# Projections and shifts made once and split from an SBUF copy, x2 spread over more steps

## The chip, the cores and the metric

One NeuronCore of one Trainium2 chip runs the whole program. The metric is the device time of one execution in microseconds; before the change it is 4831.68, the median of three runs (4823.97 to 4832.94). Engines are named as in the profile: PE (TensorE), ACT (ScalarE), DVE (VectorE), POOL (GpSimd) and SP (SyncE, which issues the DMAs here).

## The reference, cut to what matters

The input x is 32 images of 64 channels and 56x56 pixels. A first stage runs two 3x3 convolutions on signs, each with a batch norm, and adds x. The second stage is attention over all 3136 pixels of an image.

```
x2 = x + bn(conv(sign(bn(conv(sign(x))))))
q, k, v = Wq x2 + bq, Wk x2 + bk, Wv x2 + bv      # q, k: 8 channels, v: 64
att = softmax over m of (q[:, n] . k[:, m])        # 3136 x 3136 for each image
out = gamma * (sum over m of v[:, m] att[n, m]) + x2
```

## The kernel before

Two images at a time form a pair, one on the upper and one on the lower 64 partitions; there are 16 pairs. The convolutions come first, for all images; their second result is kept in DRAM as float16. The change lies in the attention stage.

**Steps.** The queries of an image are cut into 7 chunks of 448, the keys into 25 blocks of 128. One step is one block of keys against one chunk of queries, so a pair has 175 steps. PE does three things in a step: `score` (L668, scores of this step into PSUM), `tile` (L653, scores of 46 steps ahead, of which only the maximum is wanted) and `weigh` (L685, values times the probabilities of 18 steps ago). ACT takes the exponential of the scores (L832) and DVE the maximum of the tile (L940). POOL adds up the probabilities of blocks 0 to 15 of a chunk (L536, 15 additions a chunk), and a z task (L640) at step 5 of the next chunk, counted in 25, sums over partitions; ACT copies its result out (L816).

**Ring.** Scores, tiles and all tasks take turns in a ring of three PSUM slots. A turn waits until the turn three places before has been read: a score by its exponential, a tile by its maximum, a task by ACT's copy (`free`, `taken`). The order is fixed when the program is built (`all_turns`); every engine walks through the same steps and does its part of each task at the step where the task stands.

**Splitting into three parts.** Scores are made of bf16 operands. To keep precision, q and k are split into three bf16 parts: high, middle and low. A `unit` task projects 4 or 3 chunks of x2 to q and k with fp32 matmuls (L601). It has three turns. The first ends in ACT's copy to the high part (L784). The second projects again, subtracts the high part on PE with a matmul by minus the identity (L607), and ACT copies the middle part; the third projects again, subtracts both and gives the low part. Each pair makes the two units of the next pair, at steps 45, 48, 51 and 60, 63, 65. SP then writes the parts to DRAM (`parts_to_dram`) and reads them back in the order of the scores' rows (`parts_from_dram`, step 70).

**Shifts.** The maximum of each query, negated (`negate`, L948), goes into the scores as three more rows. A `shift` task turns at most 8 columns into rows by a transpose (L622) and splits them the same way: three turns, two to three steps apart, with L626 for the subtraction and L800 for ACT's copy. SP sends them through DRAM into the query operand (`shifts`). There are seven shift tasks a pair, one for each chunk.

**x2.** DVE makes x2 of the next pair in seven operations (`add_norm`, L933), each of 128x448 with two operands in SBUF: the convolution in float16 and x in float32, which is overwritten. They stand at steps 27, 29, 31 to 39. The first waits for the last chunk of x (L460), which is loaded once the result of the pair before has been stored. At the end of a chunk DVE also does `combine` (L962), `scale` (L967, step 24 of 25) and `result` (L972, one step later); scale and result read two operands in SBUF as well.

**SP** is one queue in order of program. At each step it issues what is due there, and each issue first waits for the semaphores that its data need.

Of the kernel before, what the change touches and what calls it, by code (L numbers as in the profile page):

```python
# [7 lines left out]
PAIRS = IMAGES // 2  # L8
# [65 lines left out]
FIRST_SHIFT = [29, 32, 35]  # L74
# [20 lines left out]
def stream_tasks(s):  # L95

    out = []
    for c in range(CHUNKS):
        z = BLOCKS * (c + 1) - 1 + Z_LAG
        out += [("z", c, 0, 0)] if z == s else []  # L100
        out += [("z", c, 0, -1)] if z - STEPS == s else []
        for t, step in enumerate(SHIFT_STEPS[c]):
            out += [("shift", c, t, 0)] if step == s else []
            out += [("shift", c, t, 1)] if step + STEPS == s and s < STEPS else []
    for g in range(len(GROUPS)):
        out += [("unit", g, t, 1) for t in range(SPLITS) if UNIT_STEPS[g][t] == s]
    out += [("v", g, 0, 1) for g in range(V_GROUPS) if V_STEPS[g] == s]
    out += [("v", g, 0, 0) for g in range(V_GROUPS) if V_STEPS[g] - STEPS == s]
# [12 lines left out]
def tasks_at(p, s):  # L121

    out = []
    for kind, n, t, d in stream_tasks(s):
        if 0 <= p + d < PAIRS and (d >= 0 or s < STEPS):
            out.append((kind, p + d, n, t))
    return out


def all_turns():  # L130

    turns = [("unit", 0, g, t) for g in range(len(GROUPS)) for t in range(SPLITS)]
    for m in range(LEAD):
        turns.append(("tile", 0, m, 0))
        turns += [("v", 0, FIRST_V.index(m), 0)] if m in FIRST_V else []
        turns += [("shift", 0, 0, FIRST_SHIFT.index(m))] if m in FIRST_SHIFT else []
    for p in range(PAIRS):
        for s in range(STEPS if p < PAIRS - 1 else STEPS + TAIL):
            if s < STEPS:
                turns.append(("score", p, s, 0))  # L140
                q, m = divmod(STEPS * p + s + LEAD, STEPS)
                turns += [("tile", q, m, 0)] if q < PAIRS else []
# [11 lines left out]
def build(nc, x, w_a, w_b, w_qk, w_v, cols, ident_in, half_in, out, shift_dram, parts_dram, conv_dram, z_dram, inv_dram):  # L154
# [3 lines left out]
    with ExitStack() as ctx:  # L158
# [28 lines left out]
        parts = [sb(f"part{i}", [128, CW], bf16) for i in range(3)]  # L187
        z_in4 = sb("z_in4", [CW // 4, 4, 4])
# [7 lines left out]
        minus = sb("minus", [128, 128], bf16)  # L196
# [58 lines left out]
        minus_ready = sem("minus_ready")  # L255
# [45 lines left out]
        def slot_of(kind, p, n, part=0):  # L301
            return TURN_OF[kind, p, n, part] % RING

        def task_bank(kind, p, n, part=0):
            return ring[slot_of(kind, p, n, part)][:, 0, :]

        def taken(kind, p, n, part=0):

            return TASK_OF[kind, p, n, part] + 1
# [40 lines left out]
        def x2_chunk(s):  # L350
            return X2_STEPS.index(s) if s in X2_STEPS else None

        @block.sync
        def _(sp):
# [107 lines left out]
            def body(p, carry, prep):  # L462
                for s in steps_of(prep):
# [16 lines left out]
                    for kind, q, n, part in tasks_at(p, s - 2) if s > 1 else []:  # L480
                        if kind == "unit" and part == SPLITS - 1:
                            parts_to_dram(q, n)
                        elif kind == "shift" and part == SPLITS - 1:
# [580 lines left out]
```

## Time and profile before

| | |
|---|---|
| median of three runs | 4831.68 us |
| profiled execution | 4830.72 us |
| its span | 4828.8 us |
| granted PE clock, mean | 0.981 |
| PE busy | 4552.8 us, 94% |
| DVE busy | 3561.1 us, 74% |
| POOL busy | 3560.0 us, 74% |
| ACT busy | 3137.4 us, 65% |

The table says which engine is busy, not which one sets the time. For that the timeline is read by steps: start times of one line, one after the other, give the length of a step or a chunk, and a figure in brackets at the end of a row is the idle time of that engine just before it, with what ended it. A row that ends in x4 or x8 has merged so many instructions of one line. Times in the timeline count from the start of the span. PEclk is the granted clock of PE as a share of 2.4 GHz.

### The profile page before, as it was taken

What the parts mean: (1) busy time and instruction counts of PE and PEld (TensorE: products, weight loads), DVE (VectorE), ACT (ScalarE), POOL (GpSimd) and SP (SyncE); (2) the same over time, 40 slices, a digit from 0 to 9 for tenths busy, and PEclk for the clock granted to TensorE, in tenths of its full rate; (3) what the DMA queues carried; (4) which work ended last, traced back from release to release, by engine and by line L of the source; (5) the groups of instructions that cost most, each with busy time, mean ns of one, the idle gap of its engine ahead of it and who ended that gap; (6) DMA issues with size and microseconds to landing.
All of it is one profiled execution on the core that took longest, in us unless ns stands there. A gap on an engine that the chain in (4) does not pass through costs nothing.

```text
span 4828.8 us, 126623 instructions
## 1 busy us (share of the span) xinstructions
PE 4552.8 (94%) x54552; PEld 1737.3 (36%) x54552; DVE 3561.1 (74%) x3905; ACT 3137.4 (65%) x3810; POOL 3560.0 (74%) x1698
## 2 busy tenths in 40 slices
PE   7877999999999999999999999999999999999999
PEld 5552333333333333333333333333333333333333
DVE  3558777878777777777777777777777777777783
ACT  7863666656666665666666565666666665666665
POOL 0005787878788787878878787778878787887887
PEclk9986999999999999999999999999999999999999
DMA  8650101011010101011010101101010101101000
GB/s 263 177 154 11 40 22 41 23 30 31 25 36 20 41 20 41 20 29 32 20 41 22 39 22 31 32 24 38 20 41 20 40 21 29 32 20 29 16 16 17
DMA packets 182510, 195.87 MB, mean 41 GB/s; under 512 B 96224, under 2 KB 171328, under 8 KB 179648
## 3 DMA queue, kind: packets, MB, share of 16 engines
q1 hardware_dynamic: 181952, 187.78, 15.6%
q8 instruction: 429, 7.03, 0.6%
q14 instruction: 129, 1.06, 0.1%
HBM read 110.64 MB, written 49.99 MB: 33 GB/s over the span
## 4 chain that ended last, share of the span: by engine, by line
PE 70%; DVE 12%; ACT 7%; issue 6%; DMA 4%; POOL 0%; SPq 0%; ACTq 0%; POOLq 0%; DVEq 0%
PE bank L685 32%; PE ring L653 11%; PE ring L640 10%; PE ring L668 9%; DVE maxes L940 7%; ACT big L832 3%; DMA xbuf<-in_x 2%; DVE xbuf L933 2%; PE ring L616 2%; PE ring L622 2%; PE ring L601 2%; DVE sums L967 1%; DVE xbuf L972 1%; ACT qk L739 1%; ACT values L739 1%
## 5 line engine op out<-in xcount | busy, mean ns | idle before, releaser
L940 DVE TENSOR_REDUCE maxes<-ring 128x2 f32<-128x896 f32 x2800 | 3021.1, 1090 | 976.8 <-PE ring L653 886.6
L536 POOL TENSOR_TENSOR sums<-sums,big 128x896 f32<-128x896 f32 x1568 | 3309.6, 2111 | 183.0 <-ACT big L832 63.6
L832 ACT ACTIVATE big<-ring 128x896 f32<-128x896 f32 (+1 forms) x2800 | 2564.2, 916 | 713.2 <-PE ring L668 675.6
L685 PE MATMUL bank<-big,values 64*64 64x448 f32 x22400 | 2585.9, 536 | 13.0 <-DVE sums L962 13.0
L653 PE MATMUL ring<-qk 48*64 48x448 bf16 x11200 | 1049.8, 366 | 94.8 <-DVE maxes L940 63.2
L668 PE MATMUL ring<-qk 51*64 51x448 bf16 x11200 | 1030.2, 358 | 61.6 <-DVE maxes L940 49.3
L685 PEld LDWEIGHTS bank<-big,values 64*64 64x64 f32 x22400 | 802.3, 134 | 231.2 <-DVE sums L962 35.2
L536 POOL TENSOR_TENSOR sums<-big 128x896 f32<-128x896 f32 x112 | 233.9, 2088 | 741.9 <-ACT big L832 741.9
L653 PEld LDWEIGHTS ring<-qk 48*64 48x64 bf16 x11200 | 319.3, 104 | 1010.9 <-ACT big L832 872.5
L668 PEld LDWEIGHTS ring<-qk 51*64 51x64 bf16 x11200 | 320.3, 104 | 861.9 <-DVE maxes L940 447.0
L640 PE MATMUL ring<-big,ones 128*32 128x448 f32 x4032 | 466.6, 562 | 0.0
L816 ACT ACTIVATE big<-ring 128x448 f32<-128x448 f32 x112 | 60.8, 543 | 479.0 <-PE ring L640 479.0
L514 POOL MEMSET qk<- 128x3200 bf16 x2 | 5.5, 2766 | 323.1 <-DVEq L918 323.1
L640 PEld LDWEIGHTS ring<-big,ones 128*32 128x32 f32 x4032 | 138.4, 114 | 238.4 <-issue 238.4
L800 ACT ACTIVATE shift<-ring 8x128 bf16<-8x128 f32 (+1 forms) x336 | 89.5, 266 | 198.4 <-PE ring L626 125.1
L881 DVE BATCH_NORM_STATS2 values<-big 128x6 f32<-128x448 f16 x160 | 88.2, 613 | 162.0 <-ACT big L745 161.9
L933 DVE SCALAR_TENSOR_TENSOR xbuf<-big,small,xbuf 128x448 f32<-128x448 f16 x112 | 175.7, 1573 | 26.6 <-DMA xbuf<-in_x 26.4
L622 PE MATMUL ring<-ident,neg 128*8 128x128 f32 (+1 forms) x672 | 130.6, 277 | 23.0 <-DVE maxes L940 21.1
L784 ACT ACTIVATE part<-ring,small 128x448 bf16<-128x448 f32 (+1 forms) x96 | 60.6, 632 | 127.3 <-PE ring L607 85.3
L616 PEld LDWEIGHTS ring<-wv,xbuf 128*128 128x128 f32 (+1 forms) x800 | 99.3, 194 | 80.3 <-DVE maxes L940 69.7
L622 PEld LDWEIGHTS ring<-ident,neg 128*8 128x8 f32 (+1 forms) x672 | 32.1, 86 | 260.7 <-DVE maxes L940 224.0
L616 PE MATMUL ring<-wv,xbuf 128*128 128x128 f32 (+1 forms) x800 | 122.0, 295 | 3.1 <-DVE maxes L940 3.1
(83 smaller groups left out, 1596.7 us busy)
## 6 DMA issues: line engine op xcount, KB each, us to landing
xbuf<-in_x SPq DMA_DIRECT2D x18, 1568.0 KB, 11.4
big<-inverse_rows SPq DMA_DIRECT2D x224, 112.0 KB, 2.9
out<-xbuf SPq DMA_DIRECT2D x112, 224.0 KB, 2.0
xbuf<-in_x SPq DMA_DIRECT2D x98, 224.0 KB, 2.5
conv_rows<-big SPq DMA_DIRECT2D x16, 784.0 KB, 5.6
big<-conv_rows SPq DMA_DIRECT2D x15, 784.0 KB, 4.3
qk<-part_rows SPq DMA_DIRECT2D x96, 98.0 KB
sums<-sums SPq DMA_DIRECT2D x22, 413.2 KB, 4.1
```

Source lines behind the costliest of these rows:

```text
L536: nc.gpsimd.tensor_tensor(acc, sl[0] if n == 0 else acc, sl[-1], ALU.add).then_inc(pool_added, 1)
L601: m = nc.tensor.matmul(misc[32 * i:32 * i + 32, 0:CW], wqk[:, 0:32], xbuf[:, par, c * CW:(c + 1) * CW], start=True, stop=(part == 0))
L616: m = nc.tensor.matmul(misc[0:rows, 128 * g:128 * g + 128], xbuf[:, par, 128 * j:128 * j + rows], wv[:, :], start=True, stop=True)
L622: m = nc.tensor.matmul(misc[0:k, 0:128], neg[:, 0:k], ident[:, :], start=True, stop=(part == 0))
L640: m = nc.tensor.matmul(misc[32 * i:32 * i + 32, 0:CW], ones[:, 0:32], source[b], start=(k < 2), stop=(k >= len(sources) - 2))
L653: t = nc.tensor.matmul(ring[slot][h:h + 64, b, 0:CW], qT[parity(p)][lo:lo + TERM_ROWS, 128 * j + h:128 * j + h + 64], kT[parity(p)][lo:lo ...
L668: m = nc.tensor.matmul(ring[slot][h:h + 64, b, 0:CW], kT[par][lo:lo + SCORE_ROWS, 128 * j + h:128 * j + h + 64], qT[par][lo:lo + SCORE_ROW ...
L685: m = nc.tensor.matmul(banks[h][CH * b:CH * b + CH, 0:CW], v[parity(p)][keys, j, CH * b:CH * b + CH], probs[keys, j, b, :], start=(j == 0) ...
L739: nc.scalar.activation(signs[g % SIGN_SLOTS][lo:lo + CH, i, 1:1 + SIDE, 1:1 + SIDE], rows, ACT.Sign, bias=bias[lo:lo + CH], scale=part_sca ...
L832: nc.scalar.activation(slot(j, rows), ring[slot_of("score", p, s)][0:rows, :, 0:CW], ACT.Exp).then_inc(exp_done, 1)
L933: nc.vector.scalar_tensor_tensor(xs, src, S("scale_b"), xs, ALU.mult, ALU.add).then_inc(x2_ready, 1)
L940: nc.vector.tensor_reduce(maxes[0:rows, :, j, c], ring[slot][0:rows, :, 0:CW], AX, ALU.max).then_inc(reduced, 1)
```

## The change

Each projection and each transpose is done once, in one turn. ACT makes two copies from PSUM: the high part in bf16 and the whole in float32 into SBUF (`unit_rest`, `shift_rest`). POOL subtracts the high part from the copy, ACT makes the middle part of it some steps later (`UNIT_MID`, `SHIFT_MID`), and POOL subtracts that and writes the low part. POOL's parts are placed behind given additions of its own stream (`UNIT_BEHIND`, `SHIFT_BEHIND`: pair ahead, chunk, addition of the first and of the second part). SP sends the parts off `UNIT_OUT` or `SHIFT_OUT` steps behind the turn. The seven x2 operations stay on DVE and move to other steps. The constant `minus` and its matmuls go.

```
-X2_STEPS = [27, 29, 31, 33, 35, 37, 39]
+X2_STEPS = [28, 36, 46, 52, 64, 72, 77]
-UNIT_STEPS = [(45, 48, 51), (60, 63, 65)]
-PARTS_STEP = 70
+UNIT_STEPS = [58, 83]
-SHIFT_STEPS = [(-16, -13, -11), (7, 9, 11), (33, 36, 38), (53, 56, 58), (83, 86, 88), (108, 111, 113), (133, 136, 138)]
+SHIFT_STEPS = [-16, 7, 33, 53, 83, 108, 133]
+UNIT_MID, UNIT_OUT = 6, 13
+SHIFT_MID, SHIFT_OUT = 5, 9
+PARTS_STEP = UNIT_STEPS[-1] + UNIT_OUT + 2
+UNIT_BEHIND = [(1, 2, 5, 9), (1, 3, 5, 9)]
+SHIFT_BEHIND = [(1, 6, 4, 6), (0, 0, 3, 5), (0, 1, 4, 6), (0, 2, 1, 3), (0, 3, 4, 6), (0, 4, 4, 6), (0, 5, 4, 6)]
...
+        def tasks_before(p, s, kind, lag):
+            out = []
+            for at_pair, at_step in ((p, s - lag), (p - 1, s - lag + STEPS)):
+                if at_pair >= 0 and 0 <= at_step and (at_pair == p or at_step < STEPS):
+                    out += [(q, n) for k, q, n in tasks_at(at_pair, at_step) if k == kind]
+            return out
...
             def parts_to_dram(p, g):
-                for t in range(SPLITS):
-                    sp.wait_ge(misc_taken, taken("unit", p, g, t))
+                for t, (ready, value) in enumerate([(misc_taken, taken("unit", p, g)), (unit_mid, at(p, 2, g + 1)),
+                                                    (unit_low, at(p, 2, g + 1))]):
+                    sp.wait_ge(ready, value)
...
             def shifts(p, c):
-                sp.wait_ge(misc_taken, taken("shift", p, c, SPLITS - 1))
+                sp.wait_ge(misc_taken, taken("shift", p, c))
+                sp.wait_ge(shift_mid, at(p, CHUNKS, c + 1))
+                sp.wait_ge(shift_low, at(p, CHUNKS, c + 1))
...
+            def unit_part(p, g, second):
+                n = group_rows(g)
+                if not second:
+                    pool.wait_ge(misc_taken, taken("unit", p, g))
+                    nc.gpsimd.tensor_tensor(unit_rest[0:n, :], unit_rest[0:n, :], parts[0][0:n, :], ALU.subtract)\
+                        .then_inc(unit_less_high, 1)
+                else:
+                    pool.wait_ge(unit_less_high, at(p, 2, g + 1))
+                    pool.wait_ge(unit_mid, at(p, 2, g + 1))
+                    nc.gpsimd.tensor_tensor(parts[2][0:n, :], unit_rest[0:n, :], parts[1][0:n, :], ALU.subtract)\
+                        .then_inc(unit_low, 1)
+
+            def shift_part(p, c, second):
...
             def body(p, carry, prep):
...
                         nc.gpsimd.tensor_tensor(acc, sl[0] if n == 0 else acc, sl[-1], ALU.add).then_inc(pool_added, 1)
+                        for g, (d, chunk, once, twice) in enumerate(UNIT_BEHIND):
+                            if (c, n) in ((chunk, once), (chunk, twice)) and p + d < PAIRS:
+                                unit_part(nxt(p, d), g, n == twice)
+                        for k, (d, chunk, once, twice) in enumerate(SHIFT_BEHIND):
+                            if (c, n) in ((chunk, once), (chunk, twice)) and p + d < PAIRS:
+                                shift_part(nxt(p, d), k, n == twice)
...
                     for i, c in enumerate(range(lo, hi)):
                         m = nc.tensor.matmul(misc[32 * i:32 * i + 32, 0:CW], wqk[:, 0:32], xbuf[:, par, c * CW:(c + 1) * CW],
-                                             start=True, stop=(part == 0))
-                    for t in range(part):
-                        m = nc.tensor.matmul(misc[0:rows, 0:CW], minus[0:rows, 0:rows], parts[t][0:rows, :],
-                                             start=False, stop=(t == part - 1))
+                                             start=True, stop=True)
...
-                    m = nc.tensor.matmul(misc[0:k, 0:128], neg[:, 0:k], ident[:, :], start=True, stop=(part == 0))
-                    for t in range(part):
-                        m = nc.tensor.matmul(misc[0:k, 0:128], minus[0:k, 0:k], shift[0:k, t, :],
-                                             start=False, stop=(t == part - 1))
-                    m.then_inc(turned, 1)
+                    nc.tensor.matmul(misc[0:k, 0:128], neg[:, 0:k], ident[:, :], start=True, stop=True).then_inc(turned, 1)
...
-            def take_unit(p, g, t):
+            def take_unit(p, g):
...
-                nc.scalar.activation(parts[t][0:n, :], misc[0:n, 0:CW], ACT.Identity, bias=S("qk_bias")[0:n], scale=1.0)\
+                nc.scalar.activation(parts[0][0:n, :], misc[0:n, 0:CW], ACT.Identity, bias=S("qk_bias")[0:n], scale=1.0)
+                nc.scalar.activation(unit_rest[0:n, :], misc[0:n, 0:CW], ACT.Identity, bias=S("qk_bias")[0:n], scale=1.0)\
                     .then_inc(misc_taken, 1)
+
+            def mid_unit(p, g):
+                n = group_rows(g)
+                act.wait_ge(unit_less_high, at(p, 2, g + 1))
+                nc.scalar.activation(parts[1][0:n, :], unit_rest[0:n, :], ACT.Copy).then_inc(unit_mid, 1)
...
```

`shift_part`, the new `take_shift` and `mid_shift` do the same with `shift` and `shift_rest` for at most 8 rows of 128. ACT does its middle parts behind the exponential and the tasks of the step that is UNIT_MID or SHIFT_MID behind the turn.

## Rows read from the trace of the kernel before

**Rows 1.** The page's first part, PE of the whole span.

```profile
PE 4552.8 (94%) x54552; PEld 1737.3 (36%) x54552; DVE 3561.1 (74%) x3905; ACT 3137.4 (65%) x3810; POOL 3560.0 (74%) x1698
```

**Rows 2.** ACT timeline, L816: start us, us, engine, line, op, [idle before <-releaser].

```profile
1800.84 0.54 ACT L816 ACTIVATE big<-ring 128x448 f32<-128x448 f32 x1 [4.01 <-PE ring L640]
...
1841.34 0.54 ACT L816 ACTIVATE big<-ring 128x448 f32<-128x448 f32 x1 [5.63 <-PE ring L640]
...
1889.49 0.54 ACT L816 ACTIVATE big<-ring 128x448 f32<-128x448 f32 x1 [4.01 <-PE ring L640]
...
1930.16 0.54 ACT L816 ACTIVATE big<-ring 128x448 f32<-128x448 f32 x1 [4.01 <-PE ring L640]
...
1966.95 0.54 ACT L816 ACTIVATE big<-ring 128x448 f32<-128x448 f32 x1 [4.02 <-PE ring L640]
```

**Rows 3.** PE timeline, pair 5, steps 110 to 114, scores.

```profile
1972.05 0.36 PE L668 MATMUL ring<-qk 51*64 51x448 bf16 x4
...
1973.25 0.36 PE L668 MATMUL ring<-qk 51*64 51x448 bf16 x4
...
1974.95 0.38 PE L668 MATMUL ring<-qk 51*64 51x448 bf16 x4
...
1976.11 0.36 PE L668 MATMUL ring<-qk 51*64 51x448 bf16 x4
...
1977.94 0.38 PE L668 MATMUL ring<-qk 51*64 51x448 bf16 x4
```

**Rows 4.** PE timeline, pair 5, steps 48 to 52, scores.

```profile
1872.42 0.36 PE L668 MATMUL ring<-qk 51*64 51x448 bf16 x4
...
1877.40 0.36 PE L668 MATMUL ring<-qk 51*64 51x448 bf16 x4
...
1880.01 0.38 PE L668 MATMUL ring<-qk 51*64 51x448 bf16 x4
```

**Rows 5.** PE timeline, pair 5, behind the first and the third x2.

```profile
1834.36 0.38 PE L668 MATMUL ring<-qk 51*64 51x448 bf16 x4 [2.12 <-DVE maxes L940]
...
1846.47 0.39 PE L622 MATMUL ring<-ident,neg 128*8 128x128 f32 x2 [1.45 <-DVE maxes L940]
```

**Rows 6.** Windows: stretch, its us, busy us of PE to POOL, PEclk, DMA share, GB/s.

```profile
1835.00:1840.00 5.00, 5.00 (x40) 1.37 (x36) 1.89 (x3) 0.71 (x1) 4.84 (x3) 0.66 0.00 0
```

**Rows 7.** ACT timeline, pair 5, around a shift copy and a unit copy.

```profile
1970.98 0.27 ACT L800 ACTIVATE shift<-ring 6x128 bf16<-6x128 f32 x1 [0.33 <-PE ring L622]
...
1972.46 0.92 ACT L832 ACTIVATE big<-ring 128x896 f32<-128x896 f32 x1 [0.23 <-PE ring L668]
...
1897.58 0.63 ACT L784 ACTIVATE part<-ring,small 96x448 bf16<-96x448 f32 x1 [0.99 <-PE ring L601]
...
1898.11 1.83 ACT L832 ACTIVATE big<-ring 128x896 f32<-128x896 f32 x2
```

**Rows 8.** DVE timeline, pair 5, the first, third and fourth x2 (L933).

```profile
1832.10 1.20 DVE L933 SCALAR_TENSOR_TENSOR xbuf<-big,small,xbuf 128x448 f32<-128x448 f16 x1 [1.61 <-DMA xbuf<-in_x]
...
1842.96 2.45 DVE L933 SCALAR_TENSOR_TENSOR xbuf<-big,small,xbuf 128x448 f32<-128x448 f16 x1
...
1847.33 0.67 DVE L933 SCALAR_TENSOR_TENSOR xbuf<-big,small,xbuf 128x448 f32<-128x448 f16 x1
```

**Rows 9.** POOL timeline, the addition beside the third x2.

```profile
1842.84 2.09 POOL L536 TENSOR_TENSOR sums<-sums,big 128x896 f32<-128x896 f32 x1 [2.84 <-ACT big L832]
```

**Rows 10.** POOL timeline, the end of one chunk and the start of the next.

```profile
1960.27 30.30 POOL L536 TENSOR_TENSOR sums<-sums,big 128x896 f32<-128x896 f32 x14
...
1994.89 2.09 POOL L536 TENSOR_TENSOR sums<-big 128x896 f32<-128x896 f32 x1 [4.32 <-ACT big L832]
```

**Rows 11.** DVE timeline, scale and result of the same chunk.

```profile
1991.56 0.67 DVE L967 SCALAR_TENSOR_TENSOR sums<-sums,col,big 128x448 f32<-128x448 f32 x1
...
1993.15 0.67 DVE L972 SCALAR_TENSOR_TENSOR xbuf<-sums,small,xbuf 128x448 f32<-128x448 f32 x1
```

**Rows 12.** Line L972: count, duration ns min/median/max, first and last start us.

```profile
L972 DVE SCALAR_TENSOR_TENSOR xbuf<-sums,small,xbuf x112: 665/675/2414, 495.9 to 4825.6; 128x448 f32<-128x448 f32 x112
```

More of the change, by code:

```diff
@@ L99, in stream_tasks @@
         z = BLOCKS * (c + 1) - 1 + Z_LAG
[L100 to L108, printed above, removed]
-    return out
-assert all(SHIFT_STEPS[c][0] >= max_step(SHIFT_LAST[c]) + 2 for c in range(CHUNKS))
-assert FIRST_SHIFT[0] > SHIFT_LAST[0] and len(FIRST_V) == sum(s < STEPS for s in V_STEPS)
+        out += [("z", c, 0)] if z == s else []
+        out += [("z", c, -1)] if z - STEPS == s else []
+        out += [("shift", c, 0)] if SHIFT_STEPS[c] == s else []
+        out += [("shift", c, 1)] if SHIFT_STEPS[c] + STEPS == s and s < STEPS else []
+    out += [("unit", g, 1) for g in range(len(GROUPS)) if UNIT_STEPS[g] == s]
+    out += [("v", g, 1) for g in range(V_GROUPS) if V_STEPS[g] == s]
+    out += [("v", g, 0) for g in range(V_GROUPS) if V_STEPS[g] - STEPS == s]
+    return out
+assert all(SHIFT_STEPS[c] >= max_step(SHIFT_LAST[c]) + 2 for c in range(CHUNKS))
+assert FIRST_SHIFT > SHIFT_LAST[0] and len(FIRST_V) == sum(s < STEPS for s in V_STEPS)
 def chunk_end(s, lag):
@@ L123, in tasks_at @@
     out = []
-    for kind, n, t, d in stream_tasks(s):
+    for kind, n, d in stream_tasks(s):
         if 0 <= p + d < PAIRS and (d >= 0 or s < STEPS):
-            out.append((kind, p + d, n, t))
+            out.append((kind, p + d, n))
     return out
 def all_turns():
-    turns = [("unit", 0, g, t) for g in range(len(GROUPS)) for t in range(SPLITS)]
+    turns = [("unit", 0, g) for g in range(len(GROUPS))]
     for m in range(LEAD):
-        turns.append(("tile", 0, m, 0))
-        turns += [("v", 0, FIRST_V.index(m), 0)] if m in FIRST_V else []
-        turns += [("shift", 0, 0, FIRST_SHIFT.index(m))] if m in FIRST_SHIFT else []
+        turns.append(("tile", 0, m))
+        turns += [("v", 0, FIRST_V.index(m))] if m in FIRST_V else []
+        turns += [("shift", 0, 0)] if m == FIRST_SHIFT else []
     for p in range(PAIRS):
@@ L139, in all_turns @@
             if s < STEPS:
-                turns.append(("score", p, s, 0))
+                turns.append(("score", p, s))
                 q, m = divmod(STEPS * p + s + LEAD, STEPS)
-                turns += [("tile", q, m, 0)] if q < PAIRS else []
+                turns += [("tile", q, m)] if q < PAIRS else []
             turns += tasks_at(p, s)
@@ L299, in parity, with slot_of, task_bank, taken @@
             return p % 2
[L301 to L309, printed above, removed]
+        def slot_of(kind, p, n):
+            return TURN_OF[kind, p, n] % RING
+        def task_bank(kind, p, n):
+            return ring[slot_of(kind, p, n)][:, 0, :]
+        def taken(kind, p, n):
+            return TASK_OF[kind, p, n] + 1
         def acc_of(p, c):
@@ L479, in body @@
                         inverse_from_dram(*at_z)
[L480 to L483, printed above, removed]
-                            shifts(q, n)
+                    for q, g in tasks_before(p, s, "unit", UNIT_OUT):
+                        parts_to_dram(q, g)
+                    for q, c in tasks_before(p, s, "shift", SHIFT_OUT):
+                        shifts(q, c)
                     if prep and s == PARTS_STEP:
@@ L577, in _, with free @@
             pe.wait_ge(folded, 1)
-            def free(kind, p, n, part=0):
-                turn = TURN_OF[kind, p, n, part] - RING
+            def free(kind, p, n):
+                turn = TURN_OF[kind, p, n] - RING
                 if turn < 0:
                     return
-                old, q, k, t = TURNS[turn]
+                old, q, k = TURNS[turn]
                 if old == "score":
@@ L696, in body @@
                         weigh(*back(p, s - PV_LAG), s >= STEPS)
-                    for kind, q, n, part in tasks_at(p, s):
-                        task(kind, q, n, part)
+                    for kind, q, n in tasks_at(p, s):
+                        task(kind, q, n)
             first = 0
@@ L703, in _ @@
             for g in range(len(GROUPS)):
-                for t in range(SPLITS):
-                    task("unit", first, g, t)
+                task("unit", first, g)
             for m in range(LEAD):
@@ L848, in body @@
                             take_z(q, n)
+                    for q, g in tasks_before(p, s, "unit", UNIT_MID):
+                        mid_unit(q, g)
+                    for q, c in tasks_before(p, s, "shift", SHIFT_MID):
+                        mid_shift(q, c)
             first = 0
```

97 lines of the change are left out of this document (61 added, 36 removed).

## The prediction

> **What bounds the kernel now.** I read the engine totals first: PE is busy for 94% of the span [rows 1], so a change shows where it takes time from PE or makes PE wait. Nearly all of the span is attention, 16 pairs of 7 chunks of 25 steps, so I next read the ACT timeline for the copy of z (L816), one per chunk, as a ruler [rows 2]. A plain chunk takes 1966.95 - 1930.16 = 36.79 us; the stretch from step 5 to 30 takes 40.50, that from 30 to 55 takes 48.15 and that from 55 to 80 takes 40.67. So 3.71 + 11.36 + 3.88 = 18.95 us of each pair are extra, and they lie where x2 and the unit turns stand. The same copies repeat within 0.1 us in pairs 1 to 12, so one pair stands for all.
>
> Then the PE timeline, step by step. The start of a score (L668) to the next is one step. Plain ones take 1.20 (1972.05 to 1973.25) and 1.16 (1974.95 to 1976.11), mean 1.18. The step that holds a second shift turn takes 1974.95 - 1973.25 = 1.70, that with a third 1977.94 - 1976.11 = 1.83 [rows 3]. So these two turns cost 0.52 + 0.65 = 1.17 us a chunk. A second unit turn, with the two steps that settle behind it, takes 1877.40 - 1872.42 = 4.98 against 3 x 1.18, so 1.44; the third takes 2.61 - 1.18 = 1.43 [rows 4].
>
> The x2 operations stop PE through DVE. PE sits 2.12 us behind the first and 1.45 behind the third of a pair [rows 5], since a tile's PSUM slot comes free only behind its maximum on DVE. After the 2.12 the granted clock falls: 0.66 in 1835 to 1840 [rows 6], so part of it at 1.2 of the two levels 1.2 and 2.4 GHz, which draws out the z matmuls of step 30. Of the 18.95 us the three turns of the second unit group are 3.88 and those of the first 1.2 + 1.44 + 1.43 = 4.07 (1.2: the first turn, 3.88 less two of about 1.35). That leaves 18.95 - 7.95 = 11.0 us a pair to x2, clock included.
>
> **The change, for one inner pair.**
> *Shift turns.* 14 of 21 go, each with its transpose (L622), its subtracting matmuls (L626) and its ring slot: 7 x 1.17 = 8.2 us less. ACT keeps three copies a chunk: two run back to back at the one turn, one five steps later. A copy takes 0.27 and ACT idles 0.23 a step [rows 7], so I put them at nothing; without that cover it would be 0.2 each, 1.4 us.
>
> *Unit turns.* Four of six go: 1.44 + 1.43 and 3.88 - 1.2 = 2.68, together 5.5 us. Two things come back. ACT now copies twice in a row: the copy starts at 1897.58 and the next exponential 0.53 later with no gap [rows 7], so it is late already, and a second copy delays it and the tile behind it by another 0.53: 2 x 0.53. The middle part, six steps on, is an ACT copy from SBUF for which no row stands; between 0 (hidden in the gap) and 0.63, I take 0.53 - 0.23 = 0.3 each. Net -5.5 + 1.1 + 0.6 = -3.8.
>
> *x2.* Seven operations of one kind. How long one takes depends on GpSimd: the one at 1842.96 took 2.45 us and ended at 1845.41, 0.48 after GpSimd's addition, which ran from 1842.84 for 2.09; the one at 1847.33 took 0.67 [rows 8, 9]. So an x2 waits for the addition that is under way and then needs 0.48. If it falls at any time of a 2.17 us cycle it takes between 0.67 and 2.57, mean 1.5. PE is late by less: the 2.45 gave a gap of 1.45 on PE [rows 5, 8], so with its overlap of 0.08 some 0.9 is slack; that one stood right behind a z, where DVE has caught up, so elsewhere I take 0.7. Spaced, each costs 1.5 - 0.08 - 0.7 = 0.7: 4.9 a pair. Those of steps 52 and 77 stand two steps behind scale and result on DVE and find the slack used: 0.4 each more. The first waited 1.61 for its load [rows 8]; moved one step, 0.4 to 0.6 is left. Sum 6.3, against 11.0: -4.7. From both sides: all at 0.67 cost under 1, all at 2.57 cost 13.
>
> *GpSimd and what it blocks.* It gets four subtractions of 128x448 or 96x448 a pair and fourteen of at most 8x128. The nearest row is its 128x896 addition, 2.09 us; by columns I take 1.05 and 0.3, and 2.09 is the upper bound of each. That is 8.4 us a pair. It has 4.32 us idle in front of each plain chunk [rows 10], more in the others, so it keeps up. But that idle time is what lets DVE's scale (L967) and result (L972) pass: they read two SBUF operands as x2 does, stand at 1991.56 and 1993.15, and take 0.67 because GpSimd ended its chunk at 1960.27 + 30.30 = 1990.57 and began the next at 1994.89 [rows 10, 11]. The longest L972 of the trace took 2.41 [rows 12]. After the change GpSimd's fifth operation of a chunk is followed by a wait for the shift's copy: the turn's copy ends at 1971.25 and GpSimd would be there at 1960.27 + 4 x 2.17 = 1968.95 [rows 7, 10], so it idles 2.5 us there, about 0.9 for the middle part, and spends 0.6 on the two subtractions. Its chunk then ends some 4 us later, while the chunk gets 1.2 shorter: the gap is used up, and scale and result start against running additions in every plain chunk. By the phase worked out from these rows the two cost 0.65 together in a chunk with the shift at its eighth step, and nearly 2 where that is one step off; spread evenly 1.66. They are the last on DVE before the tile that PE already waits for, so PE pays it all. I take 1.3 in five chunks and 0.4 in chunks 1 and 2, which stay longer: +7.3. Bounds: 0 and 7 x 3.6 = 25 (both 2.5, less 1.35).
>
> The Trainium skill, "SBUF — State Buffer", section "Who interferes with whom", says that a VectorE instruction with two SBUF inputs and a GpSimd instruction that reads SBUF exclude each other, and that the one issued first holds the pair throughout. Rows 8, 9 and 12 agree. By that rule the work moved to GpSimd isn't free for DVE, though the two share no data.
>
> *New waits.* ACT's middle copy waits for GpSimd's first subtraction, and queued behind it are the exponentials on which PE's tiles wait; GpSimd does that part as soon as the turn's copy lands, three steps ahead of the shift's middle and about two of the unit's, so nothing; if it were late, PE would pay it one to one. Behind GpSimd's own waits stand its additions, which the z matmuls want about five steps into the next chunk; ending 0.5 to 2 us into it they are in time.
>
> *What else moves.* SP's part stores go from steps 53 and 67 to 71 and 96, parts_from_dram from 70 to 98, conv_to_sbuf from 41 to 79. The first tile needs the parts at step 129, 31 steps or 37 us on; x2 needs conv at 28 of the next pair. SP waits there for GpSimd's last part; behind it are only stores with spare steps. Shift rows leave two steps later (92 for 90) and are wanted at 100. The prologue trades three short PE turns for GpSimd's two operations and stays within 2 us. At nothing; if the shift rows came late, a chunk would begin later by the excess.
>
> **The sum.** -8.2 - 3.8 - 4.7 + 7.3 = -9.4 a pair, times 15 = -141; the last pair, with the shifts but no x2 or unit, makes about nothing. The profiled execution took 4830.7 (span 4828.8 and 1.9 around it), 1 below the median of 4831.7. So 4690.
>
> **The rivals.**
> 1. *Scale and result stay free.* If GpSimd still ends before them, +7.3 falls away: -16.7 x 15 = -250, 4580. For it: 4.32 us of gap now. Against: the wait for the shift's copy alone takes 2.5. Chance 0.14.
> 2. *Spacing gives nothing.* Each x2 finds an addition at its start, its load wait returns, and the clock still falls at step 30: x2 stays at 11. Then -4.7 x 15 = -70, 4760. For it: the third x2 stood alone behind a z and still held PE for 1.45 [rows 5, 8]. Against: by the phase only some of them meet an addition that has just begun, and between operations lie five to twelve steps in which DVE catches up. Chance 0.14.
> 3. *Slower: GpSimd without a gap blocks scale and result for a whole addition, chunk after chunk.* The waits tie GpSimd to the steps, so the phase repeats; at the worst phase 3.6 x 7 = 25 a pair, net 25 - 16.7 = +8.5, 4960. It decides from 16.7 / 7 = 2.4 us a chunk on. For it: L972 at 2.41 exists. Against: both would have to start just behind the start of an addition, and they are 1.6 us apart in a cycle of 2.17. Chance 0.08, with milder forms between.
>
> **How the numbers follow.** My forecast 4690 has 0.6, with its own range of 4630 to 4750; rivals as above, the rest between. The range of 4575 to 4795 takes in the first two and most bounds of x2; it leaves out the third and the far ends. About 0.2% is what a measurement tells from no change, here 10 us. Faster 0.88, same 0.04, slower 0.08.
>
> **What would show it.** In the profile after: L601 a third as often, L607 and L626 gone; plain chunks by the z copies near 36.8 - 1.2 + 1.3, so little changed; the stretch from 30 to 55 down from 48 to about 40; L967 and L972 with means of 1.0 to 1.5 where they had 0.68; x2 at a mean near 1.5; GpSimd's idle time moved from the head of a chunk to behind its fifth and seventh operation; no clock fall at step 30. I'm wrong if plain chunks fall to 35.6 (rival 1), if the two stretches with x2 stay above 45 (rival 2), or if plain chunks lengthen (rival 3).

## The result, and the profile after

The changed kernel takes 4784.34 us (median of 4, 4780.16 to 4789.82) where the kernel before took 4831.77 in the same session: a ratio of 0.9906, 95% interval 0.9889 to 0.9923. It is 47 us faster; 141 were forecast. The sign and the range held, the size did not: a third of the gain came. The profiled execution took 4782.8, with a span of 4780.7 against 4828.8.

The page's first part, answering [rows 1]:

```profile
PE 4348.8 (91%) x53224; PEld 1678.8 (35%) x53224; DVE 3727.7 (78%) x3905; ACT 3100.2 (65%) x3809; POOL 3752.2 (78%) x1986
```

PE has 204 us less work, yet the span lost only 48: PE now waits more, and DVE and GpSimd are both busier. The ruler of [rows 2], the ACT timeline of pair 5 for the copy of z (now L880), says where:

```profile
1784.97 0.54 ACT L880 ACTIVATE big<-ring 128x448 f32<-128x448 f32 x1 [4.01 <-PE ring L691]
...
1824.26 0.54 ACT L880 ACTIVATE big<-ring 128x448 f32<-128x448 f32 x1 [5.83 <-PE ring L691]
...
1865.80 0.54 ACT L880 ACTIVATE big<-ring 128x448 f32<-128x448 f32 x1 [3.94 <-PE ring L691]
...
1907.72 0.54 ACT L880 ACTIVATE big<-ring 128x448 f32<-128x448 f32 x1 [3.94 <-PE ring L691]
...
1946.54 0.54 ACT L880 ACTIVATE big<-ring 128x448 f32<-128x448 f32 x1 [4.01 <-PE ring L691]
...
1983.01 0.54 ACT L880 ACTIVATE big<-ring 128x448 f32<-128x448 f32 x1 [3.94 <-PE ring L691]
```

The stretch from step 30 to 55 fell from 48.15 to 1865.80 - 1824.26, thus to 41.54. From 55 to 80 it is 41.92 where it was 40.67, from 80 to 105 it is 38.82 where it was 36.79: x2 and the second unit turn moved there. A plain chunk takes 36.47 for 36.79, though its shift turns did give their time back, as the scores of steps 110 to 114 on the PE timeline show, answering [rows 3]:

```profile
1951.63 0.36 PE L719 MATMUL ring<-qk 51*64 51x448 bf16 x4
1952.83 0.36 PE L719 MATMUL ring<-qk 51*64 51x448 bf16 x4
1953.98 0.36 PE L719 MATMUL ring<-qk 51*64 51x448 bf16 x4
1955.18 0.36 PE L719 MATMUL ring<-qk 51*64 51x448 bf16 x4
1956.33 0.36 PE L719 MATMUL ring<-qk 51*64 51x448 bf16 x4
```

Four steps take 4.70 where they took 5.89: 1.19 less a chunk (1.17 forecast). So a plain chunk lost 0.9 elsewhere. The POOL timeline of such a chunk, answering [rows 10], holds the cause:

```profile
1938.52 2.09 POOL L585 TENSOR_TENSOR sums<-big 128x896 f32<-128x896 f32 x1
1940.69 8.62 POOL L585 TENSOR_TENSOR sums<-sums,big 128x896 f32<-128x896 f32 x4
1951.07 0.42 POOL L566 TENSOR_TENSOR shift_rest<-shift_rest,shift 6x128 f32<-6x128 f32 x1 [1.76 <-ACT shift_rest L859]
1951.45 4.24 POOL L585 TENSOR_TENSOR sums<-sums,big 128x896 f32<-128x896 f32 x2
1956.84 0.42 POOL L571 TENSOR_TENSOR shift<-shift_rest,shift 6x128 bf16<-6x128 f32 x1 [1.14 <-ACT shift L864]
1957.23 17.79 POOL L585 TENSOR_TENSOR sums<-sums,big 128x896 f32<-128x896 f32 x8
1974.98 2.08 POOL L585 TENSOR_TENSOR sums<-big 128x896 f32<-128x896 f32 x1
```

GpSimd idles 1.76 us behind its fifth operation and 1.14 behind its seventh, waiting for ACT's copies, and starts the next chunk at 1974.98 without a pause: the gap of 4.32 is gone. Groups of lines (count | busy, mean ns of one | idle before), answering [rows 12] and its neighbours:

```profile
L566 POOL TENSOR_TENSOR shift_rest<-shift_rest,shift 8x128 f32<-8x128 f32 (+1 forms) x112 | 52.8, 471 | 281.3 <-ACT shift_rest L859 281.3
L571 POOL TENSOR_TENSOR shift<-shift_rest,shift 8x128 bf16<-8x128 f32 (+1 forms) x112 | 46.9, 418 | 266.2 <-ACT shift L864 266.2
L1001 DVE SCALAR_TENSOR_TENSOR xbuf<-big,small,xbuf 128x448 f32<-128x448 f16 x112 | 194.9, 1745 | 9.4 <-DMA xbuf<-in_x 9.2 <-DVE small L1067 0.2
L1040 DVE SCALAR_TENSOR_TENSOR xbuf<-sums,small,xbuf 128x448 f32<-128x448 f32 x112 | 169.3, 1511 | 0.1
L1035 DVE SCALAR_TENSOR_TENSOR sums<-sums,col,big 128x448 f32<-128x448 f32 x112 | 142.6, 1273 | 1.3 <-DMA big<-inverse_rows 1.2
```

GpSimd waits 547 us in all for shift copies, 4.9 a chunk. Scale (L1035) has a mean of 1.27 and the result (L1040) one of 1.51, both 0.67 or 0.68 before at the median; x2 (L1001) got longer on the mean, 1.75, though its operations stand apart. Scale and result on the DVE timeline, answering [rows 11], and below them the addition that GpSimd runs beside the result:

```profile
1932.65 1.55 DVE L1035 SCALAR_TENSOR_TENSOR sums<-sums,col,big 128x448 f32<-128x448 f32 x1
1934.12 1.08 DVE L1008 TENSOR_REDUCE maxes<-ring 128x2 f32<-128x896 f32 x1
1935.12 1.50 DVE L1040 SCALAR_TENSOR_TENSOR xbuf<-sums,small,xbuf 128x448 f32<-128x448 f32 x1
```

```profile
1933.80 2.35 POOL L585 TENSOR_TENSOR sums<-sums,big 128x896 f32<-128x896 f32 x1
```

The addition ends at 1936.15, the result at 1936.62: 0.47 later, as [rows 8, 9] had it for an x2. PE waits for the maximum that stands behind the result on DVE, as its next score shows (PE timeline):

```profile
1937.68 0.38 PE L719 MATMUL ring<-qk 51*64 51x448 bf16 x4 [1.10 <-DVE maxes L1008]
```

That the result starts 1.32 behind the addition's start is no chance, as the runs show below.

### The profile page after: what moved, and what is told of

Read it like the earlier page. It is cut to its first block, busy times and chain, and to the rows that moved or that the text cites. A ratio compares the mean times of both kernels' runs of the same rounds, so it can differ in the third digit from the quotient of the medians.

```text
span 4780.7 us, 124159 instructions
## 1 busy us (share of the span) xinstructions
PE 4348.8 (91%) x53224; PEld 1678.8 (35%) x53224; DVE 3727.7 (78%) x3905; ACT 3100.2 (65%) x3809; POOL 3752.2 (78%) x1986
## 4 chain that ended last, share of the span: by engine, by line
PE 65%; DVE 18%; ACT 6%; issue 6%; DMA 4%; POOL 1%; SPq 0%; ACTq 0%; POOLq 0%; DVEq 0%
PE bank L736 31%; PE ring L704 11%; PE ring L691 9%; PE ring L719 9%; DVE maxes L1008 8%; DVE xbuf L1001 3%; DVE sums L1035 3%; DVE xbuf L1040 3%; DMA xbuf<-in_x 2%; PE ring L673 2%; ACT big L896 2%; ACT qk L789 1%; ACT sums L789 1%; PE ring L615 1%; ACT values L789 1%
## 5 line engine op out<-in xcount | busy, mean ns | idle before, releaser
L585 POOL TENSOR_TENSOR sums<-sums,big 128x896 f32<-128x896 f32 x1568 | 3352.4, 2138 | 105.0 <-ACT big L896 5.3
L691 PE MATMUL ring<-big,ones 128*32 128x448 f32 x4032 | 444.8, 542 | 0.0
L880 ACT ACTIVATE big<-ring 128x448 f32<-128x448 f32 x112 | 61.0, 544 | 488.3 <-PE ring L691 488.3
L566 POOL TENSOR_TENSOR shift_rest<-shift_rest,shift 8x128 f32<-8x128 f32 (+1 forms) x112 | 52.8, 471 | 281.3 <-ACT shift_rest L859 281.3
L571 POOL TENSOR_TENSOR shift<-shift_rest,shift 8x128 bf16<-8x128 f32 (+1 forms) x112 | 46.9, 418 | 266.2 <-ACT shift L864 266.2
L1001 DVE SCALAR_TENSOR_TENSOR xbuf<-big,small,xbuf 128x448 f32<-128x448 f16 x112 | 194.9, 1745 | 9.4 <-DMA xbuf<-in_x 9.2
L1040 DVE SCALAR_TENSOR_TENSOR xbuf<-sums,small,xbuf 128x448 f32<-128x448 f32 x112 | 169.3, 1511 | 0.1
L1035 DVE SCALAR_TENSOR_TENSOR sums<-sums,col,big 128x448 f32<-128x448 f32 x112 | 142.6, 1273 | 1.3 <-DMA big<-inverse_rows 1.2
L691 PE MATMUL ring<-sums,ones 128*32 128x448 f32 x448 | 106.7, 554 | 31.4 <-DVE maxes L1008 24.8
```

What stands on the lines that cost most here:

```text
L585: nc.gpsimd.tensor_tensor(acc, sl[0] if n == 0 else acc, sl[-1], ALU.add).then_inc(pool_added, 1)
L691: m = nc.tensor.matmul(misc[32 * i:32 * i + 32, 0:CW], ones[:, 0:32], source[b], start=(k < 2), stop=(k >= len(sources) - 2))
L1001: nc.vector.scalar_tensor_tensor(xs, src, S("scale_b"), xs, ALU.mult, ALU.add).then_inc(x2_ready, 1)
L1035: nc.vector.scalar_tensor_tensor(weighted, weighted, C("gamma"), inv_z, ALU.mult, ALU.mult).then_inc(scaled, 1)
L1040: nc.vector.scalar_tensor_tensor(xs, weighted, S("gbv"), xs, ALU.add, ALU.add).then_inc(chunk_done, 1)
```

## The experiments

In the order in which they settled something. Ratios are to the kernel before, timed beside each.

**e1: the split without GpSimd's part.**

```
-  pool: unit_part / shift_part calls behind UNIT_BEHIND, SHIFT_BEHIND
-  act.wait_ge(shift_less_high, ...)
+  act.wait_ge(misc_taken, taken("shift", p, n))
-  activation(shift[0:k, 1, :], shift_rest[0:k, :], Copy)
+  activation(shift[0:k, 1, :], shift_rest[0:k, :], Copy, scale=0.0)
```

> The kernel after without GpSimd's 18 subtractions a pair and the waits on them; the middle parts are written as zero times the copy and the low parts stay zero, so the scores have bf16 operands alone. ACT's copies, PE's turns and the x2 steps stay. Theory A (GpSimd's additions shut out DVE's operations with two SBUF operands, and the subtractions with their waits use up the idle time in which scale and result used to pass): GpSimd idles about 3 us in front of a plain chunk again, L967 and L972 return to 0.67 us from means of 1.27 and 1.51, step 1 of a chunk falls from 2.42 to about 1.5, a plain chunk from 36.5 to about 35.6, and the time falls by some 11 us a pair to 4600 to 4640 us. Rival B (PE is now faster, so DVE's unchanged work is simply late; the longer operations only show the queue): the two operations stay above 1 us and the time falls by less than 30 us, 4755 or more.

4534.61 us, ratio 0.9384 (0.937 to 0.9398): 250 below the changed kernel, and below what was expected. The groups of x2, scale and result:

```profile
L993 DVE SCALAR_TENSOR_TENSOR xbuf<-big,small,xbuf 128x448 f32<-128x448 f16 x112 | 107.6, 965 | 11.5 <-DMA xbuf<-in_x 11.3 <-DVE small L1059 0.2
L1027 DVE SCALAR_TENSOR_TENSOR sums<-sums,col,big 128x448 f32<-128x448 f32 x112 | 84.9, 758 | 0.9 <-DMA big<-inverse_rows 0.8
L1032 DVE SCALAR_TENSOR_TENSOR xbuf<-sums,small,xbuf 128x448 f32<-128x448 f32 x112 | 78.6, 702 | 0.1
```

With GpSimd's subtractions and their waits gone, all three are short and a gap of at least 3.0 us stands at the heads of the chunks (in front of GpSimd's first addition) again. GpSimd's part costs 250 us, though it does only some 166 us of subtracting (the four groups) on an engine with idle time.

**e2 and e3: each half of the change alone.** e2 is the kernel before with the new x2 steps:

```
-X2_STEPS = [27, 29, 31, 33, 35, 37, 39]
+X2_STEPS = [28, 36, 46, 52, 64, 72, 77]
-UNIT_STEPS = [(45, 48, 51), (60, 63, 65)]
+UNIT_STEPS = [(58, 61, 64), (83, 86, 89)]
-PARTS_STEP = 70
+PARTS_STEP = 94
```

> The kernel before with the x2 steps of after, and with the unit turns moved behind them (58, 61, 64 and 83, 86, 89, the parts read back at 94) because the first unit needs four x2 chunks; splitting stays on PE. Theory A: GpSimd keeps its gap, L967 and L972 stay at 0.68; spacing takes x2 from 11 us of stall a pair to 6 to 8, since each still waits for the addition under way: 4770 to 4800 us. Rival C (the spacing is what made the change faster, and the split gave nothing or lost): 4785 or less, as fast as the kernel after or faster. Rival D (spacing gives nothing, as PE waits for each operation wherever it stands): within 10 us of 4832.

4721.20, ratio 0.9768 (0.9754 to 0.9783). e3 is the changed kernel with the old x2 steps, thus the split alone:

```
-X2_STEPS = [28, 36, 46, 52, 64, 72, 77]
+X2_STEPS = [27, 29, 31, 33, 35, 37, 39]
```

> The kernel after with x2 back at steps 27, 29, ... 39; all else as after. Theory A: without a gap on GpSimd the x2 operations cost about 10 us a pair in either place (10.1 read from the steps of after, 11.0 from before), so the time rises by little, 4785 to 4815 us. Rival C (spacing is the gain): 4830 to 4860 us.

4730.99, ratio 0.9794 (0.9777 to 0.981). Spacing alone gives 111 us, the split alone 101, both together 47. The groups of x2, e2 and then e3:

```profile
L933 DVE SCALAR_TENSOR_TENSOR xbuf<-big,small,xbuf 128x448 f32<-128x448 f16 x112 | 126.2, 1131 | 10.8 <-DMA xbuf<-in_x 10.5 <-DVE small L999 0.2
```

```profile
L1001 DVE SCALAR_TENSOR_TENSOR xbuf<-big,small,xbuf 128x448 f32<-128x448 f16 x112 | 101.3, 909 | 24.0 <-DMA xbuf<-in_x 23.7 <-DVE small L1067 0.2
```

The same seven steps cost a mean of 1.13 beside GpSimd's old pattern and 1.75 beside its new one; the old burst, 1.57 before, costs 0.91 beside the new one, because it falls into GpSimd's new waits (steps 30.8 to 34.1 and 38.4 to 39.0 of pair 5). My expectation for e3 missed that: I had the burst stay expensive. An x2 has no cost of its own; it has one for its place in GpSimd's pattern, and the split shifts that pattern.

**e5: the shift parts later, so that GpSimd need not wait.**

```
-SHIFT_BEHIND = [(1, 6, 4, 6), (0, 0, 3, 5), (0, 1, 4, 6), (0, 2, 1, 3), ...
+SHIFT_BEHIND = [(1, 6, 6, 9), (0, 0, 6, 9), (0, 1, 6, 9), (0, 2, 3, 6), ...
```

> The kernel after with the shift's two subtractions placed later among GpSimd's additions: behind the seventh and the tenth operation (the fourth and the seventh in chunk 2), where the copies that they wait for are long there. The work stays, the waits go (in the trace of after GpSimd idles 281 and 266 us in front of the two, some 34 us a pair). Theory A in the form that waits are the larger half: GpSimd's idle time returns to the head of a chunk, about 2 us of it in a plain one; L1040's mean falls from 1.51 towards 0.7 to 1.0, L1035 keeps some of its wait, the stall at step 1 shrinks, and the time falls by 50 to 120 us, to 4665 to 4735. Rival W (the work alone fills the gap, waits merely sit in time that is free anyway): within 20 us of 4784.

4611.03, ratio 0.9551 (0.9534 to 0.9568): 173 faster than the changed kernel, more than expected. Its POOL timeline, the heads of two chunks and the shift parts between:

```profile
1905.27 2.09 POOL L585 TENSOR_TENSOR sums<-big 128x896 f32<-128x896 f32 x1 [3.10 <-ACT big L896]
...
1920.35 0.42 POOL L566 TENSOR_TENSOR shift_rest<-shift_rest,shift 8x128 f32<-8x128 f32 x1
...
1927.13 0.42 POOL L571 TENSOR_TENSOR shift<-shift_rest,shift 8x128 bf16<-8x128 f32 x1
...
1941.32 2.09 POOL L585 TENSOR_TENSOR sums<-big 128x896 f32<-128x896 f32 x1 [3.04 <-ACT big L896]
```

No wait in front of a part, and 3 us idle at six of the seven heads. The result's mean falls to 0.82, scale's to 1.11, x2's to 1.07. So of e1's 250 us the waits are the larger share: 173 come back with every subtraction still on GpSimd. These 173 hold, besides the waits, whatever the new places of the additions do to scale, result and x2; no run parts the two.

**e7 and e8: the gap of the kernel before filled**, by two additions in SBUF (e7) or five memsets (e8) behind each chunk's last addition.

```
+  for f in range(2):
+      nc.gpsimd.tensor_tensor(scratch[:, :], acc, acc, ALU.add) ...  # e7
+  for f in range(5):
+      nc.gpsimd.memset(scratch[:, :], 0.0) ...                      # e8
```

> The kernel before, with GpSimd's idle 4.33 us in front of each chunk filled by two additions of 128x896 of its own sum into a scratch tile that nobody reads (2.17 us each). Nothing else changes. Theory A: scale and result meet them and take about 1.6 and 1.2 us where they took 0.68, PE waits at step 0 and 1, and the time rises by 1 to 1.7 us a chunk, 110 to 190 us, to 4940 to 5020. Rival (an engine whose sum nobody waits for costs nothing): within 10 us of 4832.

> The kernel before, with the same idle time filled by five memsets of the scratch tile, 128x896 each, which write SBUF and read nothing; about as long in total as the two additions. Theory A with the rule that it is GpSimd's reads that shut out a second SBUF operand of DVE: scale and result stay at 0.68 and the time within 15 us of 4832. Rival F (any GpSimd instruction shuts DVE out, or the longer GpSimd stream delays the next chunk): 4900 or more, as with the additions.

e7 takes 4871.24 (ratio 1.0083, 1.0068 to 1.0098), e8 4858.33 (1.0055, 1.004 to 1.007). GpSimd's filling and the result of one chunk (POOL, then DVE timeline), for e7:

```profile
2000.75 3.70 POOL L541 TENSOR_TENSOR scratch<-sums 128x896 f32<-128x896 f32 x2
```

```profile
2003.84 1.10 DVE L978 SCALAR_TENSOR_TENSOR xbuf<-sums,small,xbuf 128x448 f32<-128x448 f32 x1
```

and for e8:

```profile
1999.10 4.45 POOL L540 MEMSET scratch<- 128x896 f32 x5
```

```profile
2001.59 0.67 DVE L977 SCALAR_TENSOR_TENSOR xbuf<-sums,small,xbuf 128x448 f32<-128x448 f32 x1
```

Beside additions, which read, the result ends at 2004.94, 0.49 behind the filling's end at 2004.45; beside memsets, which only write, it keeps its 0.67 and plain chunks stay at 36.79. So a busy GpSimd is not the price, one that reads SBUF is. The Trainium skill, "SBUF — State Buffer", section "Who interferes with whom", says the same of writes: a VectorE instruction with two SBUF inputs is held up by GpSimd's reads and not by its writes alone. e7 cost 39 us where 110 to 190 were expected, since in five of the seven chunks the result met only the last 0.61 of a filling and in two it met none; and the first x2, which the fillings move too, fell from 1.24 to 0.76 at the median. e8 was expected within 15 of 4832; its 26 come from the first x2, 1.24 to 2.13 at the median, which the shifted additions now meet.

**e6: x2 in two or three at a time behind z**, where PE has 5.4 us of z matmuls to do and needs no tile.

```
-X2_STEPS = [28, 36, 46, 52, 64, 72, 77]
+X2_STEPS = [30, 30, 55, 55, 55, 80, 80]
```

> The kernel after with x2 at steps 30 (two), 55 (three) and 80 (two), that is behind the last maximum before a z task, during which DVE idles 4.06 us in a plain chunk. Splitting and GpSimd's waits stay. Theory A: an x2 costs PE what it is late beyond DVE's slack, so two of about 1.7 us vanish behind a z and three leave 1 to 2 us; from 10.1 us a pair to about 2, and the time falls to 4650 to 4690. Rival E (PE's waits are not x2's doing but GpSimd's): within 20 us of 4784.

4636.78, ratio 0.9596 (0.9582 to 0.961). Its x2 group:

```profile
L1001 DVE SCALAR_TENSOR_TENSOR xbuf<-big,small,xbuf 128x448 f32<-128x448 f16 x112 | 231.7, 2114 | 0.4 <-DVE small L1067 0.2 <-DMA xbuf<-in_x 0.2
```

x2 is longer than ever, 2.11, and the kernel 147 us faster: DVE's time counts only where PE's next tile waits for it. Scale and result stayed at 1.21 and 1.51. The same steps in the kernel before (e11, unit turns as in e2):

> The kernel before (splitting on PE, GpSimd with additions alone) with x2 behind z at 30, 30, 55, 55, 55, 80, 80 and the unit turns at 58, 61, 64 and 83, 86, 89. Theory A: the cost of x2 goes from 11 us a pair to 1 or 2, 15 x 9.5 = 142 us: 4680 to 4710, a little below the 4721 of spacing alone. The distance to the kernel with both edits is then what the split is worth when GpSimd's work stays out of DVE's way: by the turns, 8.2 + 3.8 a pair, about 180 us less what scale and result still wait.

4700.28, ratio 0.9738 (0.9722 to 0.9754). So the same place is good with either pattern, where the spaced steps were good with one.

**e9: e5 and e6 together, and e10: scale and result both a step later on top.**

> The kernel after with both single edits that helped: the shift's subtractions later among the additions, and x2 at 30, 30, 55, 55, 55, 80, 80 behind the last maximum before z. Theory A: the first edit already lowered what x2 costs (mean 1.07 us, some 5.5 us of stall a pair left by the steps), so the gains overlap: 15 x 4.5 = 68 us below 4611, 4520 to 4560. Rival S (two separate losses, simply added): 4784 - 173 - 147 = 4464.

> As the kernel with both edits, with scale and result one step later each. With the shift's subtractions late, GpSimd idles from 24.5 to 26.7 of each chunk's steps, and scale at 24.1 starts just ahead of that. Theory A: one step later both fall into the idle time, their means go to 0.7, and the 4.5 us a pair above the old 0.3 at steps 0 and 1 go: 50 to 70 us below the kernel with both edits. Rival: result now meets the next chunk's first addition and takes 2.5; no gain, or slower.

e9 takes 4572.36 (ratio 0.9476, 0.9456 to 0.9496): the two gains of 173 and 147 overlap, since e5 had also made x2 cheap; 212 is left. The third x2 at step 55 costs 1.4 a pair. e10 takes 4581.78 (0.9489, 0.9475 to 0.9504), no gain: five chunks lose what they still paid, but in the two behind the unit parts scale and result, which moved together, still meet additions and pay more (scale 1.86 and 2.40 where it took 0.83 and 1.38).

**e4: one addition fewer a chunk for GpSimd** (PE_FIRST 16 to 15; PE takes the block).

> The kernel after with one addition a chunk moved from GpSimd to PE (blocks 0 to 14 instead of 0 to 15 on GpSimd). PE gets four matmuls of 448 columns more in each z task, about 0.4 us a chunk. Theory A: GpSimd's chunk ends 2.2 us earlier, so L972 and part of L967 pass in its gap; their means fall below 1 us, step 1 of a chunk to about 1.5, and the time falls in spite of PE's extra work, by 40 to 100 us to 4685 to 4745. Rival B: nothing but PE's extra work, 0.4 x 112 = 45 us slower, 4830.

4843.66, ratio 1.0023 (1.0012 to 1.0034): a miss. PE's block costs 0.72 us a chunk, not 0.4, and the gap that comes back is 0.61, in which the result fits in one chunk of the seven (mean 1.40). An addition of 2.09 less bought 0.61 of gap; that GpSimd had been late by the rest is my reading and not shown apart.

**e12: the result alone a step later, in the changed kernel.** Why does the result take 1.50 in every chunk of the inner pairs, to within 0.02?

```
-OUT_LAG = PV_LAG + 7
+OUT_LAG = PV_LAG + 8
```

> The kernel after with the result (and what follows it) one step later; scale stays. Two theories of why the result takes 1.50 us in every chunk of the kernel after. Fixed phase: a scale that meets an addition ends 0.48 us behind it, GpSimd's next addition starts 0.40 before that end, one maximum of 0.92 lies between scale and result, so the result always starts 1.33 into an addition of 2.35 and waits for the 1.02 left. With two maxima between, it starts some 2.3 into that addition, with 0.0 to 0.3 left: the result falls to 0.7 to 0.8 in most chunks, scale stays near 1.27, and the time falls by 0.75 x 7 x 15 = 80 to about 4705 (4690 to 4740). If it just misses the addition's end it meets the next one whole instead: 2.5 each, time about 4870; also a fixed phase. Chance: if the 1.50 is a mean over phases, or the price of any result beside a busy GpSimd, it stays between 1.2 and 1.7 and the time stays within 20 us of 4784.

4711.2, ratio 0.9766 (0.975 to 0.9782), as the theory of the fixed phase had it. The groups of the two lines, and of one chunk the result (DVE) and the addition that was under way (POOL):

```profile
L1035 DVE SCALAR_TENSOR_TENSOR sums<-sums,col,big 128x448 f32<-128x448 f32 x112 | 141.9, 1267 | 0.5 <-DMA big<-inverse_rows 0.4
L1040 DVE SCALAR_TENSOR_TENSOR xbuf<-sums,small,xbuf 128x448 f32<-128x448 f32 x112 | 78.5, 701 | 0.1
```

```profile
1953.35 0.66 DVE L1040 SCALAR_TENSOR_TENSOR xbuf<-sums,small,xbuf 128x448 f32<-128x448 f32 x1
```

```profile
1951.03 2.36 POOL L585 TENSOR_TENSOR sums<-sums,big 128x896 f32<-128x896 f32 x1
```

The addition has 0.04 left when the result starts, so the result passes in 0.66. GpSimd still has no gap, and scale still costs 1.27; of these two lines only the distance from scale to result changed, by one maximum. What follows the result moved a step too: the first x2 waits a median of 1.51 for its load where it waited 0.58, so that some of the gain at the heads is lost again.

**e13: the same on top of e9.**

> The kernel with the later shift parts and x2 behind z (4572 us), and the result one step later. There the result takes 1.50 in two of seven chunks, those in which GpSimd has no gap, and 0.67 in five. Fixed phase: the two fall to 0.7 to 0.8, the five stay, and the time falls by 2 x 0.75 x 15 = 22 to about 4550 (4535 to 4560). Chance: no change, 4565 to 4580. A later result may also give back the gap in those chunks, which would make it some 10 us less again.

4549.15, ratio 0.9427 (0.9413 to 0.9441), result 0.67 in every chunk. This is the fastest full version: 235 us below the changed kernel, which was timed in another session, and 276 below the 4825.14 of the kernel before beside it.

## Why the prediction was right in sign and wrong in size

For a ruler I take, for each of the 175 steps, the shortest time (start of one exponential to the next, mean of the inner pairs) among six kernels with the new turns: the changed one, e1, e3, e5, e6 and e9. What a kernel needs above it is the price of its collisions. Per inner pair:

- *Shift turns*: -8.2 forecast; 7 x 1.19 = -8.3 measured. Right.
- *Unit turns*: -3.8 forecast. A turn with its two settling steps takes 5.42 against 3 x 1.18, so 1.9; two are 3.8 where there were 7.95: -4.15. Right in sum; the second copy costs 0.68 a unit where I had 0.53, and the middle copy next to nothing where I had 0.3.
- *x2*: 11.0 to 6.3 forecast. It cost 11.7 by this ruler (what is left of before's 24.15 without the turns) and costs 10.1: -1.6 for -4.7. **This term failed.** I let an x2 fall at any time of GpSimd's cycle, mean 1.5. The steps repeat their phase in every pair: all seven meet an addition, four of them take 2.07 to 2.13 at the median, and the mean is 1.75. The slack of 0.7 held for five of them (that of step 36 takes 1.73 and delays PE by 0.94); they cost 5.0 together where I had 3.9. The first costs 1.8 where I had 1.2 with its load. The operation of step 52 costs 2.85 where I had 1.1: it takes 2.10, finds no slack at all (2.10 less the overlap of 0.08 in every second pair, 2.02), and in the other pairs the granted clock falls behind it (3.67). The 0.5 that is left stands at no one step.
- *Scale and result*: +7.3 forecast, +10.5 measured in the first two steps of the seven chunks. **This term failed too.** The mechanism was right: waits in the middle, the gap gone, means of 1.27 and 1.51. The size was not. I took 0.65 to 1.66 a chunk "by the phase" of the steps and 0.4 in chunks 1 and 2; it is 1.5 a chunk on the mean (0.9 to 2.0), chunks 1 and 2 included, as their gap is all but gone too. The result's phase is not set by the steps: scale's own wait sets it. In six of the seven chunks scale has waited and ends 0.48 behind an addition, the next addition began 0.08 behind that end, one maximum follows, and the result starts 1.33 into an addition of 2.35: 1.02 left and 0.48, thus 1.50. In the seventh scale slips in at an addition's end, the next addition takes 2.53, and the result starts 1.50 into that, with the same sum. e12 shows it.

Sum: -8.3 - 4.15 - 1.6 + 10.5 = -3.55 a pair where -9.4 was forecast, or -50 over the 14 inner pairs. The first pair got 5.0 shorter and the last, which I had at about nothing, 3.9 longer. By the exponentials, first to last, it is -51 where -141 was forecast; the stretch behind the last one grew by 3.5, which I had at nothing, and the prologue got 0.9 shorter: -48 of span.

What was wrong ahead of both terms is that I added them. The new x2 steps were priced by a mean, and the lost gap by scale and result alone. e2 and e3 show the rest: each half is worth over 100 us, and 165 of their 212 vanish when they meet. By the ruler the clash is in x2: the first two steps of the chunks cost 10.7 a pair in e3 and 10.5 in the changed kernel, the same with either x2, while the spaced x2 costs some 3 in e2 and 10.1 beside the split, and the burst 11.7 before and 6.2 in e3. I had priced the spaced steps in a pattern of GpSimd's that the split does away with.

*Rivals.* Rival 1 (scale and result free, 4580) did not come. It priced them at 7.3 a pair; in e1, where they are nearly free, the first two steps cost 0.5 in place of 10.5, and x2 less than half of its 10.1. Rival 2 (spacing gives nothing, 4760) is nearest, as x2 stayed at 10.1, but not with all of its signs. The clock no longer falls at step 30, as forecast; it falls elsewhere, in every second pair, behind the operation of step 52 and again at step 76. The windows are of 5 us, the first at step 30 of pair 5, the second at steps 54 and 55 of pair 6 (columns as in [rows 6]):

```profile
1819.00:1824.00 5.00, 3.78 (x40) 1.20 (x40) 2.17 (x3) 0.00 (x0) 4.84 (x3) 1.00 0.00 0
2130.00:2135.00 5.00, 3.24 (x24) 1.31 (x28) 3.16 (x4) 1.51 (x2) 4.92 (x4) 0.68 0.00 0
```

From pair 2 on there are 14 such stretches where the kernel before had 13, all at step 30, and e2 has one. PE waits 1.96 us for DVE ahead of step 54's tile in pair 5, where the clock stays up, as in pair 6, where it falls; why only every second pair is open. The first x2 and the z matmuls behind it, answering [rows 5, 8] (DVE, then PE timeline):

```profile
1817.04 2.12 DVE L1001 SCALAR_TENSOR_TENSOR xbuf<-big,small,xbuf 128x448 f32<-128x448 f16 x1 [0.52 <-DMA xbuf<-in_x]
```

```profile
1820.22 0.57 PE L691 MATMUL ring<-sums,ones 128*32 128x448 f32 x2 [1.75 <-DVE maxes L1008]
```

Its wait for the load fell to 0.52 as forecast, but it met an addition and still held PE for 1.75. Rival 3 (slower) had the right principle, a phase that repeats chunk after chunk, and too high a price: 1.5 a chunk, where the other terms would have been used up at (8.3 + 4.15 + 1.6) / 7 = 2.0. So the sign held by a narrow margin, and the range by 11 us.

*The smaller steps.* ACT's middle copies waited 0.5 us in all for GpSimd's first shift parts and 2.3 for its unit parts, next to nothing, as forecast. GpSimd's small subtractions took 0.47 and 0.42 where I took 0.3, and the large ones 1.04 where I took 1.05. Its waits were 4.9 a chunk where I had 2.5 + 0.9: in chunk 2 the parts stand behind additions 1 and 3, and GpSimd idles 8.9 us there at steps 55 to 59 of pair 5.

## What to carry to other kernels

When two engines shut each other out, price the pair by phase: find where the other engine idles, ask whether the change moves that idle time, and price each move in the pattern that the whole change leaves, not in the old one. A small operation on an engine with idle time is not small if it waits in the middle of that engine's queue; put it behind enough work that its operand is there when its turn comes (173 us here). And place a long operation where the bound engine needs nothing from its engine: x2 behind z took 2.11 instead of 1.75 and saved 147 us.

## What the runs showed of the hardware

- GpSimd operations that only write SBUF don't hold up a DVE operation with two SBUF operands (0.67 beside memsets, 1.10 beside the end of an addition).
- The two engines hold up each other, and that sets a rhythm: an addition of 2.09 takes 2.35 when it starts under the tail of a DVE operation, and 2.52 in e12 when it starts under one that has just slipped in without a wait. The second of two x2 back to back took 2.51 in e6 and e9, whatever the first took. Here a DVE operation one maximum behind such a wait takes 1.50, two maxima behind it 0.67.
